# A pairwise-interaction kernel: four looked-up blocks, a new order of Pool's work, and folds by accumulating DMAs

### Which function is being tuned?

```python
e = jnp.stack([tbl_0[ids[:, 0]], ..., tbl_39[ids[:, 39]]], axis=1)   # (512, 40, 64)
vi, vj = e[:, i_idx, :], e[:, j_idx, :]                              # all pairs i < j
viW = jnp.einsum('bpd,pde->bpe', vi, W)                              # W (780, 64, 64)
z = jnp.einsum('bpe,bpe->bp', viW, vj)
h = jnp.concatenate([z, dense_ctx], axis=1)                          # (512, 796)
h = jnp.maximum(h @ W_top1 + b_top1, 0.0)
h = jnp.maximum(h @ W_top2 + b_top2, 0.0)
y = h @ W_top3
```

### What was edited?

Blocks 0, 1, 3 and 5 are looked up in place of 0, 2 and 4. The same number of batches (22) is folded, but spread otherwise (`m` 6 to 9 in place of 5 to 9), and a fold is a DMA that Pool issues, which adds one half onto the other in SBUF, with at most two under way. Pool's order of gathers and folds is a table. The ring of products has 20 buffers in place of 14, that of weights 5 in place of 7. Batches in one bank are summed two at a time; those that are due after the last slot are summed behind the first tiles of the tower. ScalarE makes its second layout from the first in place of from PSUM. Five matmuls on zeros come first on TensorE, and weight loads wait for gathers.

```diff
-SMALL_BLOCKS = [0, 2, 4]
+SMALL_BLOCKS = [0, 1, 3, 5]
...
-RW = 7
-FOLD_FROM = 5
-def folds(m):
-    if m < FOLD_FROM:
-        return 0
-    return m - 3 if m < NQ - 1 else m - 1
+RW = 5
+FOLDED = {6: 3, 7: 4, 8: 6, 9: 9}
+FOLDS_AFTER = [0] * 22 + [2, 2, 2, 2, 2, 3, 1, 3, 7, 0]
...
-PR, UR = 14, 3
+PR, UR = 20, 3
+FR = 8
...
-def sum_slot(b):
-    what, m, units, _ = BATCHES[b]
-    last = batch_last(b + 1) if what == "units" and BATCHES[b + 1][0] == "quad" else batch_last(b)
-    return min(last + (8 if m >= FOLD_FROM else 3), NS - 1)
+def groups():
+    out = []
+    for b in range(NBATCH):
+        if b and len(out[-1]) == 1 and PLACES[b][0] == PLACES[b - 1][0]:
+            out[-1].append(b)
+        else:
+            out.append([b])
+    return out
+LAG = 3
+FOLD_LAG = 10
+def sum_slots():
+    at = [max(batch_last(b) + (FOLD_LAG if BATCHES[b][3] else LAG) for b in g) for g in GROUPS]
+    return [min(max(at[:n + 1]), NS) for n in range(len(GROUPS))]
...
-    return max(FIRST_SLOT[k] - 2, FIRST_SLOT[k - 1])
+    return max(FIRST_SLOT[k] - (1 if k < 4 else 2), FIRST_SLOT[k - 1])
...
-    return max(item_slot(k) - 1, 0)
+    return 0 if k < 4 else item_slot(k) - 2
...
             for q in range(1, NP):
+                g, half = 1 + (q - 1) // 2, (q - 1) % 2
+                if g < len(GATHERED):
+                    sp.wait_ge(gathered[g % GR], 16 * BT * (2 * (g // GR) + 1 + half))
                 load_w(q)
...
-            def fold(k, q):
+            def fold(i):
+                k, q = FOLDS[i]
                 lo, hi = AT["unit", k, q, LO], AT["unit", k, q, HI]
+                if i >= 2:
+                    pool.wait_ge(folded[(i - 2) % FR], 16 * ((i - 2) // FR + 1))
                 pool.wait_ge(prod_ready, PRODS[hi + 1])
-                pool.tensor_tensor(prod[:, lo % PR, :, :], prod[:, lo % PR, :, :], prod[:, hi % PR, :, :],
-                                   ALU.add).then_inc(folded, 1)
+                pool.dma_start(prod[:, lo % PR, :, :], prod[:, hi % PR, :, :],
+                               accum_op=ALU.add).then_inc(folded[i % FR], 16)
...
+            done = 0
+            for g in range(len(GATHERED)):
+                for half in range(2):
+                    gather(g, half)
+                    for i in range(done, done + FOLDS_AFTER[2 * g + half]):
+                        fold(i)
+                    done += FOLDS_AFTER[2 * g + half]
+            for i in range(done, len(FOLDS)):
+                fold(i)
...
                 act.activation(xt[:, k % XR, :], xp[:, :], ACT.Copy).then_inc(x_ready, 1)
+                act.wait_ge(x_ready, k + 1)
...
-                        act.activation(xq[to:to + 32, k // 2, h, :], xp[of:of + 32, :],
+                        act.activation(xq[to:to + 32, k // 2, h, :], xt[of:of + 32, k % XR, :],
...
                     pe.wait_ge(x_ready, k)
-                    pe.wait_ge(xq_ready, 4 * k)
...
+            pe.wait_ge(warm_ready, 1)
+            for _ in range(WARM):
+                pe.matmul(u[:, 0, 0, :], zeros[:, 0, 0:P], zeros[:, 1, :], start=True, stop=True)
...
+            pe.wait_ge(tower_in, 16 * 6)
+            for t in range(NZ - 2):
+                top_tile(t)
+            for group in GROUPS:
+                if sum_slot(group) == NS:
+                    for b in group:
                         sum_batch(b)
...
+            for t in range(NZ - 2, NZ):
+                top_tile(t)
```

More of the change, by code:

```diff
@@ L74, in batches_in_order @@
         units = [(k, q) for k in (2 * m, 2 * m + 1) for q in range(m)]
+        n = FOLDED.get(m, 0)
         for j in range(m):
-            r = m - 1 - j
-            out.append(("units", m, units[2 * j:2 * j + 2], (r + 1) * folds(m) // m > r * folds(m) // m))
+            out.append(("units", m, units[2 * j:2 * j + 2], (j + 1) * n // m > j * n // m))
         out.append(("quad", m, [], False))
@@ L139, with sum_slot @@
         SLOT_BATCH[QUAD_END[m] - 1] = SLOT_BATCH[QUAD_END[m]] = _b
-def sum_slot(b):
-    what, m, units, _ = BATCHES[b]
-    last = batch_last(b + 1) if what == "units" and BATCHES[b + 1][0] == "quad" else batch_last(b)
-    return min(last + (8 if m >= FOLD_FROM else 3), NS - 1)
+def groups():
[6 more added lines that the diff above has]
+    return out
+GROUPS = groups()
+LAG = 3
[3 more added lines that the diff above has]
+    return [min(max(at[:n + 1]), NS) for n in range(len(GROUPS))]
+SUM_SLOT = sum_slots()
+def sum_slot(group):
+    return SUM_SLOT[GROUPS.index(group)]
+BANK_END_SLOT = [next(sum_slot(g) for g in GROUPS if b in g) for b in BANK_END]
 DENSE_ROW = (NZ - 1) * P + P - DENSE
@@ L159, in item_slot @@
         return 0
-    return max(FIRST_SLOT[k] - 2, FIRST_SLOT[k - 1])
+    return max(FIRST_SLOT[k] - (1 if k < 4 else 2), FIRST_SLOT[k - 1])
 def look_up_slot(k):
-    return max(item_slot(k) - 1, 0)
+    return 0 if k < 4 else item_slot(k) - 2
 W1_AT = 12
+WARM = 5
 def program(nc, ids, ids_small, small, row_of, w_cell, w_diag, tables, w1, w2, w3, b1, b2, dense, ident, sel, sel4, out):
@@ L208, in program @@
         y_sb = prod[0:1, 3, 0, :]
+        zeros = prod[:, PR - 1, :, :]
         u = psum("u", [P, UR, 2, B])
@@ L212, in program @@
         zp = psum("zp", [P, B])
-        h1_ps = u[:, 0:2, :, :].rearrange("p a c n -> p (a c) n")
-        h2_ps, y_ps = u[:, 2, :, :], xp[0:1, :]
+        h1_ps = [u[:, (NS - 3 + m // 2) % UR, m % 2, :] for m in range(M1)]
+        h2_ps, y_ps = u[:, (NS - 1) % UR, :, :], xp[0:1, :]
+        warm_ready = sem("warm_ready")
         ids_in = sem("ids_in")
@@ L233, in program @@
         prod_ready = sem("prod_ready")
-        folded = sem("folded")
+        folded = [sem(f"folded{r}") for r in range(FR)]
         summed = sem("summed")
@@ L273, in _ @@
             sp.wait_ge(gathered[0], 16 * 2 * BT)
-            for s in range(2, NSM):
-                load_small(s)
+            load_small(2)
             for q in range(1, NP):
+                g, half = 1 + (q - 1) // 2, (q - 1) % 2
+                if g < len(GATHERED):
+                    sp.wait_ge(gathered[g % GR], 16 * BT * (2 * (g // GR) + 1 + half))
                 load_w(q)
+                if q == 2:
+                    load_small(3)
                 if q == W1_AT:
@@ L340, in _ @@
                 for t in range(NZ - 1):
-                    if k and item_slot(k - 1) <= sum_slot(BANK_END[t]) < item_slot(k):
+                    if k and item_slot(k - 1) <= BANK_END_SLOT[t] < item_slot(k):
                         take_sums(t)
@@ L349, in _ @@
                         to, of = 64 * (k % 2) + 32 * half, 64 * half + 32 * h
-                        act.activation(xq[to:to + 32, k // 2, h, :], xp[of:of + 32, :],
+                        act.activation(xq[to:to + 32, k // 2, h, :], xt[of:of + 32, k % XR, :],
                                        ACT.Copy).then_inc(xq_ready, 1)
             for t in range(NZ - 1):
-                if sum_slot(BANK_END[t]) >= item_slot(NB - 1):
+                if BANK_END_SLOT[t] >= item_slot(NB - 1):
                     take_sums(t)
@@ L359, in _ @@
                 act.wait_ge(h1_mm, m + 1)
-                act.activation(h1_sb[:, m, :], h1_ps[:, m, :], ACT.Relu,
+                act.activation(h1_sb[:, m, :], h1_ps[m], ACT.Relu,
                                bias=b1_sb[:, m:m + 1]).then_inc(h1_act, 1)
@@ L430, in sum_batch @@
                 if is_folded:
-                    pe.wait_ge(folded, FOLDS.index(units[-1]) + 1)
+                    for unit in units:
+                        i = FOLDS.index(unit)
+                        pe.wait_ge(folded[i % FR], 16 * (i // FR + 1))
                 outs = outputs(b)
@@ L442, in sum_batch, with top_tile @@
                 mm.then_inc(summed, 1)
+            def top_tile(t):
+                pe.wait_ge(z_ready, t + 1)
+                for m in range(M1):
+                    if t == 0:
+                        pe.wait_ge(prod_ready, PRODS[NS - 2 + m // 2])
+                    mm = pe.matmul(h1_ps[m], w1_sb[:, t, m * P:(m + 1) * P], z_sb[:, t, :],
+                                   start=t == 0, stop=t == NZ - 1)
+                    if t == NZ - 1:
+                        mm.then_inc(h1_mm, 1)
+            pe.wait_ge(warm_ready, 1)
+            for _ in range(WARM):
+                pe.matmul(u[:, 0, 0, :], zeros[:, 0, 0:P], zeros[:, 1, :], start=True, stop=True)
             for n in range(NS):
@@ L448, in _ @@
                 fill(n)
-                for b in range(NBATCH):
-                    if sum_slot(b) == n:
-                        sum_batch(b)
[L453 to L460, removed]
+                for group in GROUPS:
+                    if sum_slot(group) == n:
+                        for b in group:
+                            sum_batch(b)
+            pe.wait_ge(tower_in, 16 * 6)
+            for t in range(NZ - 2):
+                top_tile(t)
+            for group in GROUPS:
+                if sum_slot(group) == NS:
+                    for b in group:
+                        sum_batch(b)
```

(5 more changed lines are left out.)

### Where does the old version spend its time?

The page is one execution under the profiler, slowest core; times in us unless marked ns, Lnnn a source line. Parts: engine busy times, 40 slices in busy tenths (PEclk is TensorE's granted clock), DMA queues, the critical chain, the costliest instruction groups (busy, mean ns, idle before and its releaser), DMA issues.

```text
span 372.3 us, 4234 instructions
## 1 busy us (share of the span) xinstructions
PE 339.1 (91%) x1644; PEld 116.3 (31%) x1644; DVE 252.6 (68%) x237; ACT 65.8 (18%) x112; POOL 234.0 (63%) x184
## 2 busy tenths in 40 slices
PE   2858999999799788597997999999999999999997
PEld 0222333333233232132332333333333333333442
DVE  3802876788578758186794978898998989990010
ACT  1143341333303030200203030120303003000011
POOL 5636465565654836837578778888898989980000
PEclk9959999999999989699898999999999999999999
DMA  8691121221221912102121221222100000000000
GB/s 230 206 397 24 19 43 56 73 73 28 79 61 32 328 57 48 48 4 73 59 67 27 63 66 25 62 72 70 63 14 15 12 14 2 0 0 2 0 0 0
DMA packets 10709, 23.40 MB, mean 63 GB/s; under 512 B 3633, under 2 KB 4401, under 8 KB 10562
## 3 DMA queue, kind: packets, MB, share of 16 engines
q1 hardware_dynamic: 6194, 18.67, 14.9%
q0 software_dynamic: 4352, 4.47, 6.0%
q10 hardware_dynamic: 144, 0.00, 0.0%
HBM read 23.12 MB, written 0.00 MB: 62 GB/s over the span
## 4 chain that ended last, share of the span: by engine, by line
PE 55%; POOL 21%; issue 12%; DMA 9%; DVE 2%; ACT 0%; POOLq 0%; DVEq 0%
PE u L418 30%; POOL gath L303 17%; PE zp L439 12%; DMA gath<-in_tbl,ids_sb 9%; PE u L457 7%; POOL prod L311 4%; DVE prod L512 2%; PE u L467 2%; PE xp L380 2%; PE u L406 2%; DMA ids_sb<-in_ids 1%; PE xp L472 0%; PE xp L474 0%; DVE prod L499 0%; ACT prod L366 0%
## 5 line engine op out<-in xcount | busy, mean ns | idle before, releaser
L512 DVE TENSOR_TENSOR prod<-u,xq 128x1024 f32<-128x1024 f32 x180 | 208.4, 1215 | 40.9 <-PE u L418 35.1
L418 PE MATMUL u<-xt,w_ring 64*128 64x512 f32 x760 | 187.3, 623 | 0.1
L303 POOL DMA_INDIRECT gath<-in_tbl,ids_sb x136 | 130.6, 960 | 70.8 <-DMA gath<-in_tbl,ids_sb 34.4
L311 POOL TENSOR_TENSOR prod<-prod 128x1024 f32<-128x1024 f32 x44 | 103.2, 2364 | 28.3 <-DVE prod L512 28.0
L418 PEld LDWEIGHTS u<-xt,w_ring 64*128 64x128 f32 x760 | 68.1, 190 | 109.1 <-issue 61.3
L439 PE MATMUL zp<-prod,sel_sb 128*32 128x512 f32 x604 | 77.1, 605 | 5.5 <-POOL prod L311 5.5
L350 ACT ACTIVATE xq<-xp 32x512 f32<-32x512 f32 x80 | 46.9, 586 | 1.7
L346 ACT ACTIVATE xt<-xp 128x512 f32<-128x512 f32 x20 | 11.9, 597 | 196.4 <-PE xp L380 149.5
L393 PE MATMUL xp<-xq,late 128*64 128x512 f32 x96 | 26.1, 704 | 11.2 <-DVE xq L490 7.4
L439 PEld LDWEIGHTS zp<-prod,sel_sb 128*32 128x32 f32 x604 | 15.6, 109 | 59.9 <-issue 39.2
L512 DVE TENSOR_TENSOR prod<-u,xt 128x1024 f32<-128x1024 f32 x10 | 12.2, 1224 | 27.0 <-PE u L418 18.7
(11 more groups left out here) (19 smaller groups left out, 29.0 us busy)
## 6 DMA issues: line engine op xcount, KB each, us to landing
w_ring<-in_w_cell SPq DMA_DIRECT2D x24, 512.0 KB, 3.7
gath<-in_tbl,ids_sb POOLq DMA_INDIRECT x136
late<-in_w_top SPq DMA_DIRECT2D x1, 1792.0 KB
late<-in_ids_small SPq DMA_DIRECT2D x3, 512.0 KB, 4.8
late<-in_small SPq DMA_DIRECT2D x2, 512.0 KB
late<-in_small SPq DMA_DIRECT2D x2, 256.0 KB
late<-in_w_top SPq DMA_DIRECT2D x1, 512.0 KB
wd_sb<-in_w_diag SPq DMA_DIRECT2D x1, 320.0 KB
```

Source lines behind the costliest of these rows:

```text
L303: pool.indirect_dma_start(gath[:, g % GR, t, half, :], None, tables[f], bass.IndirectOffsetOnAxis(ap=ids_sb[:, t, f:f + 1], axis=0),).then ...
L311: pool.tensor_tensor(prod[:, lo % PR, :, :], prod[:, lo % PR, :, :], prod[:, hi % PR, :, :], ALU.add).then_inc(folded, 1)
L418: mm = pe.matmul(u[:, n % UR, a, :], w_ring[rows, q % RW, at * P:(at + 1) * P], xt[rows, moving % XR, :], start=True, stop=True)
L512: dve.tensor_tensor(prod[:, n % PR, :, :], u[:, n % UR, :, :], x, ALU.mult).then_inc(prod_ready, 1)
```

### How fast was the old version?

| | before |
|---|---|
| time, median of 3 runs (lowest to highest) | 372.73 us (369.53 to 375.14) |
| the profiled execution: its time, its span | 374.13 us, 372.3 us |
| mean granted TensorE clock | 0.963 |
| TensorE matmuls busy | 339.1 us (91%) |
| VectorE busy | 252.6 us (68%) |
| Pool busy | 234.0 us (63%) |
| ScalarE busy | 65.8 us (18%) |

### What was expected?

TensorE was taken to set the pace from the start of the folding to the last product. 372.7 - 20.6 - 4.3 + 8.7 = 356.5 us, plus 1.5 us of small waits, made 358 us, range 346 to 375 us.

### Faster or slower?

The edit saved 4.5% of the run time.

| | before | changed |
|---|---|---|
| time, median of 10 runs (lowest to highest) | 372.4 us (369.53 to 375.14) | 358.77 us (353.7 to 363.24) |
| ratio to before, 95% interval | | 0.9553 (0.9498 to 0.9607) |
| the profiled execution: its time, its span | 374.13 us, 372.3 us | 358.27 us, 356.4 us |
| mean granted TensorE clock | 0.963 | 0.995 |
| TensorE, VectorE, Pool busy | 339.1, 252.6, 234.0 us | 345.8, 256.7, 165.0 us |

The median counts all runs; the ratio leaves out those more than 1.5% above the fastest run of the same kernel, which for the changed kernel ran at granted clocks of 0.991 to 0.995, and by the ratio the changed kernel takes 355.8 us against 372.4 us.

A forecast was written before the change was run, and what follows sets the result against it.

The forecast's parts named there:

- largest term: TensorE between 100 and 220 us: 13.5 us idle and about 7.1 us lost to the clock, all 20.6 us won.
- first half: Pool, 100 to 220 us: the change takes the adder's 2.36 us per fold, 103 us in all, off Pool.
- The first 60 us: TensorE between 20 and 60 us: half of 4.7 us idle and 3.9 us clock loss won back, 4.3 us.
- the look-up: The fourth look-up on TensorE: 26.1 us for three, so 8.7 us more.
- new small waits: Waits of VectorE and of the ring of products: 1.5 us added.
- The folds' speed: Adding DMA of 512 KB: up to twice a plain load's 3.7 us, one per 3.7 us or less, two under way.

### Why was the prediction right, and which of its reasons were not?

The time was forecast at 358 us and measured at 358.77 us, faster by over 2% as expected. The main cause of the gain is that on Pool the gathers (the indirect DMAs that fetch rows) no longer stand behind folds (adds of two halves of a product) whose operands are not there, together with one round of gathers less. With these two parts alone, the kernel before won 21.0 us between the products of the fourth and the seventh pair of blocks, where TensorE had waited for gathers and folds, and took 360.21 us in place of 370.58 us (ratio 0.9751, interval 0.9678 to 0.9825). That is a little over half of the whole gain of 4.5%; the rest comes from other parts of the change, by the profiled executions in the first 60 us above all. The prediction had the right place and the right sum, and the wrong part of the change behind its largest term.

- **Place and size of the largest term: right.** It said that TensorE loses its time between 100 and 220 us, on Pool's gathers and adds, and counted 20.6 us there. Between the products of the fourth and the seventh pair of blocks the changed kernel won 16.0 us, and with the adds put back on Pool 20.6 us. From 100 to 220 us the changed kernel's TensorE is busy for 39.99, 36.75 and 39.99 of each 40 us, against 36.19, 32.51 and 37.77.
- **Cause: wrong in its first half.** It said that the 103 us of adds taken off Pool are what frees the gathers. With the adds put back on Pool and all else as changed, the kernel took 353.86 us (ratio to before 0.9502, interval 0.9399 to 0.9606), no slower than with DMAs (0.9553, 0.9498 to 0.9607). With the DMA folds alone in the kernel before it took 386.46 us, 3.8% more, in part because the DMAs land late. What held the gathers was the wait ahead of the add: over the whole kernel Pool stood for 28.0 us until VectorE had made the products for its next fold, with gathers queued behind. With DMA folds in the old order that wait grew to 66.3 us, and TensorE waited for gathers as before (12.4 against 10.3 us).
- **What did it.** The new choice and order of folds alone, which issues the gathers up to block 14 ahead of every fold, gave a ratio of 0.9795 (0.9712 to 0.9878) and won 7.9 us in that middle stretch. The fourth look-up alone gave 1.0088 (1.0049 to 1.0127): it won 5.4 us in the middle and lost 4.3 us at the start, and most of its saved round of gathers went into a longer wait of Pool, 15.4 us ahead of the first fold. Both together won 21.0 us in the middle, with a TensorE without a gap from 60 to 180 us but for 0.1 us. That the two need each other rests on these profiled executions; by the ratios alone, 0.9795 and 0.9751, the intervals overlap. Taken out of the changed kernel, the fourth look-up costs about 11 us (ratio 0.9849 against 0.9553). The choice of folds, their order and the ring sizes were changed together and not told apart.
- **The first 60 us: too cautious.** The prediction set 4.3 us of recovered idle and clock against 8.7 us for the look-up, a loss of 4.4 us. With order and look-ups alone that is what came: the fourth pair's products started 4.2 us later than before, with a look-up at 7.1 us and the granted clock at 1.00 from 20 to 60 us, where it had been 0.89. In the changed kernel they started 3.3 us earlier. These 7.5 us belong to parts to which the prediction gave no term: the zero matmuls, the earlier look-ups and the second layout made from SBUF among them. Ahead of its second and third block TensorE stood for 3.0 and 3.2 us in the kernel before, for 0.7 us and not at all in the changed one; how the parts share this was not tried.
- **Why the sum came out: luck in part.** Two misses offset each other: 4.6 us too much in the middle (20.6 against 16.0), 7.7 us too little at the start (a loss of 4.4 against a lead of 3.3). The 4.6 us went into the wait for the first fold by DMA (3.2 us, and slower sums behind it), which the kernel with the adder back does not have. For the end it had put 1.5 us of new small waits, and 3.4 us were lost there. From the profiled spans: 3.3 + 16.0 - 3.4 = 15.9 us. The median, too, lies nearer to the forecast than the ratio does, by which the changed kernel takes 355.8 us.
- **The folds' speed: right.** It expected an adding DMA of 512 KB to take up to twice the 3.7 us of a plain load, one per 3.7 us or less. It landed in 5.3 us, and late in the kernel one was issued every 2.8 us. The last of them was issued at 323.3 us, behind the products, but the tower's first tiles hid it, as the prediction said; TensorE waited 0.85 us for a fold there.

The timeline of Pool in the changed kernel from 280 us on shows that rate, the start of each issue first:

```profile
280.31 0.85 POOL L344 DMA_DIRECT2D prod<-prod  x1 [1.81 <-DVE prod L559]
283.13 0.85 POOL L344 DMA_DIRECT2D prod<-prod  x1 [1.97 <-DMA prod<-prod]
285.93 0.85 POOL L344 DMA_DIRECT2D prod<-prod  x1 [1.94 <-DMA prod<-prod]
288.75 0.85 POOL L344 DMA_DIRECT2D prod<-prod  x1 [1.97 <-DMA prod<-prod]
```

### What carries over to other kernels?

On an engine that works in program order, look at what each instruction waits for and at what stands behind it: a short add that waits for late operands delays a gather that could have gone long ago, and moving the add elsewhere leaves the wait where it was. Issue first what depends on nothing, then what depends on the product stream. A saving ahead of such a wait goes largely into a longer wait: here a round of gathers less won 5.4 us alone and the new order 7.9 us, but both together 21.0 us in the same stretch. So parts of a change that do little alone should be tried together too.

### What did the runs show of the hardware?

An accumulating DMA of 512 KB from SBUF onto SBUF is a slower way to add than Pool's own adder, though it takes less of Pool: 5.3 us to land and 2.8 us apart with two under way, against 2.36 us for the adder, and 0.91 us of Pool for each issue. With them the DMA engines were 97% busy between 260 and 300 us, 6% with the adder. The page "DMA: Bandwidth & Descriptors" of the Trainium skill, section "SWDGE vs HWDGE vs iDMA", says that an accumulate during a DMA goes only by the software path that GpSimd issues. The trace agrees as far as it goes: the bytes of the software queue rose from 4.47 to 27.27 MB with the folds. No run tried another queue.

Pool's adder did not slow VectorE: its 128x1024 multiply took 1215 ns in the mean of 180 in the kernel before, with the adder, 1214 ns with the DMAs and 1217 ns with the adder put back. The page "SBUF — State Buffer", section "Who interferes with whom", of the Trainium skill says that a VectorE instruction with at most one SBUF input outside the two-port modes does not contend with GpSimd; this multiply reads one operand from PSUM and one from SBUF, and the three means agree with that.

The granted clock fell in or behind some gaps of TensorE. In the changed kernel it was 0.96 only in the stretch of 140 to 180 us, in which TensorE idled 3.2 us for the first fold, and 1.00 in that stretch with the adder back, where it did not. Right behind that wait it stood at 0.50, and 4 us later again at 1.00 (stretch, its length, busy us of TensorE, its weight loads, VectorE, ScalarE and Pool, then granted clock, DMA share and GB/s):

```profile
170.00:172.00 2.00, 1.87 (x12) 0.65 (x16) 0.00 (x0) 0.00 (x0) 1.42 (x2) 0.50 1.04 209
...
174.00:176.00 2.00, 2.00 (x12) 0.88 (x10) 0.63 (x1) 0.00 (x0) 1.54 (x2) 1.00 0.79 144
```

The 24 sum matmuls right behind that wait took 4.14 us, a later run of 24 took 2.71 us (two pieces of the chain of waits, start and length in us):

```profile
170.13 4.14 PE zp L468 x24
...
182.69 2.71 PE zp L468 x24
```

Not every gap did this: in the kernel before with the new order and four look-ups TensorE idled 3.2 us up to 29.7 us, and the clock stayed at 1.00 from 20 to 60 us.
